# First cross-attention: key blocks interleaved with pairs of score rows, 64-row score matmuls, unrolled

**Profile.** How to read it: one execution, slowest core, us unless ns; L and a number is a source line. 1 busy time by engine, 2 the same in 40 slices (tenths; PEclk the granted TensorE clock), 3 DMA queues, 4 the chain that set the end, 5 groups by cost and what they waited for, 6 DMA issues and landing times.

```text
span 2573.4 us, 36415 instructions
## 1 busy us (share of the span) xinstructions
PE 2255.6 (88%) x13196; PEld 1339.7 (52%) x13196; DVE 1417.5 (55%) x2915; ACT 930.7 (36%) x1521; POOL 561.9 (22%) x204
## 2 busy tenths in 40 slices
PE   5999989899998987598899899799888787778998
PEld 3555555656555553244677577544344233346776
DVE  6465563746557369723354444503315879964554
ACT  2455363635536354110254355310122443421222
POOL 3143342615344210000000000000001079930000
PEclk9999999999999998798799899899999578988999
DMA  4020120202011022100566366536940000005653
GB/s 184 1 78 29 51 78 1 79 2 78 28 52 53 1 83 82 65 1 4 229 252 238 136 257 258 205 126 218 361 173 6 0 0 0 1 4 197 223 217 114
DMA packets 54224, 267.89 MB, mean 104 GB/s; under 512 B 5249, under 2 KB 21889, under 8 KB 40753
## 3 DMA queue, kind: packets, MB, share of 16 engines
q1 hardware_dynamic: 54064, 265.76, 28.4%
HBM read 264.70 MB, written 1.05 MB: 103 GB/s over the span
## 4 chain that ended last, share of the span: by engine, by line
PE 68%; DVE 10%; issue 10%; ACT 4%; POOL 4%; DMA 2%; SPq 1%; DVEq 0%; POOLq 0%; ACTq 0%
PE ps L402 40%; PE ps L660 11%; PE ps L648 3%; PE ps L668 2%; POOL arena L1372 2%; PE ps L478 2%; PE ps L687 2%; POOL arena L1383 2%; DVE wbuf L1500 1%; PE ps L840 1%; PE ps L806 1%; DMA arena<-in_ctxT 1%; DMA wbuf<-in_ctx 1%; PE ps L413 1%; PE ps L935 1%
## 5 line engine op out<-in xcount | busy, mean ns | idle before, releaser
L402 PE MATMUL ps<-wbuf,arena 128*128 128x512 f16 (+4 forms) x2464 | 498.5, 356 | 29.1 <-DVE hn L1544 24.2
L402 PE MATMUL ps<-arena,wbuf 128*128 128x400 f16 (+2 forms) x1920 | 441.8, 390 | 27.6 <-issue 13.8
L402 PEld LDWEIGHTS ps<-wbuf,arena 128*128 128x128 f16 (+2 forms) x2464 | 230.4, 107 | 280.0 <-issue 42.6
L402 PEld LDWEIGHTS ps<-arena,wbuf 128*128 128x128 f16 (+1 forms) x1920 | 222.9, 117 | 234.8 <-issue 110.3
L660 PE MATMUL ps<-arena,wbuf 128*128 128x128 f32 x2368 | 281.0, 281 | 20.3 <-issue 20.3
L660 PEld LDWEIGHTS ps<-arena,wbuf 128*128 128x128 f32 x2368 | 274.4, 196 | 41.7 <-issue 41.7
L1500 DVE SCALAR_TENSOR_TENSOR arena<-ps,arena 128x512 f16<-128x512 f32 (+1 forms) x256 | 142.0, 587 | 213.4 <-ACT arena L994 212.4
L1332 POOL TENSOR_SCALAR arena<-arena,cols 128x1601 f32<-128x1601 f32 x32 | 138.9, 4340 | 492.3 <-DVE small L1533 490.1
L1500 DVE SCALAR_TENSOR_TENSOR wbuf<-ps,wbuf 128x400 f16<-128x400 f32 (+3 forms) x256 | 138.2, 579 | 137.6 <-ACT wbuf L994 136.6
L994 ACT ACTIVATE arena<-ps 128x512 f16<-128x512 f32 (+1 forms) x256 | 122.1, 516 | 245.9 <-PE ps L402 207.9
L994 ACT ACTIVATE wbuf<-ps 128x400 f16<-128x400 f32 (+3 forms) x256 | 119.6, 513 | 229.0 <-PE ps L402 220.0
(11 more groups left out here) (285 smaller groups left out, 3207.6 us busy)
## 6 DMA issues: line engine op xcount, KB each, us to landing
wbuf<-in_wC SPq DMA_DIRECT2D x22, 2052.0 KB, 7.2
wbuf<-in_wC SPq DMA_DIRECT2D x22, 2048.0 KB, 7.3
wbuf<-in_wF SPq DMA_DIRECT2D x15, 2048.0 KB, 7.6
wbuf<-in_ctx SPq DMA_DIRECT2D x48, 512.0 KB, 9.8
wbuf<-in_ctxT SPq DMA_DIRECT2D x28, 800.5 KB, 4.4
arena<-in_ctxT SPq DMA_DIRECT2D x24, 800.0 KB, 11.9
wbuf<-in_wF SPq DMA_DIRECT2D x15, 1024.0 KB, 4.8
wbuf<-in_wB SPq DMA_DIRECT2D x12, 1024.0 KB, 9.2
```

The lines of the kernel that those rows point to most:

```text
L402: mm = nc.tensor.matmul(out(bank), a, b, start=(k == 0), stop=(k == len(pairs) - 1))
```

**Old kernel.**

- median of 3 runs: 2570.72 us (2569.22 to 2576.87)
- profiled execution: 2575.25 us, span 2573.4 us
- PE busy: 2255.6 us (88%)
- PEld / DVE busy: 1339.7 us (52%) / 1417.5 us (55%)
- ACT / POOL busy: 930.7 us (36%) / 561.9 us (22%)
- chain that ended last: PE 68%, DVE 10%, issue 10%, ACT 4%, POOL 4%

**Reference program.**

```python
# 8 batches, 64 latents, 1601 context rows, 16 heads of 32, D = 512
Q, K, V = norm(x) @ W_q.T, ctx @ W_k.T, ctx @ W_v.T         # by heads
scores = einsum('bhqd,bhkd->bhqk', Q, K) / sqrt(32)
scores = scores - slopes[h] * (qpos - kpos)                 # masked keys: -inf
e = exp(scores - max(scores))
attn = e / (1 + sum(e))
x = x + (attn @ V) @ W_o.T
# then: RWKV block, expert FFN, second cross-attention, Mamba block, expert FFN
```

**Change tried.** Keys, scores, transposes and weighing are interleaved by blocks of 128 key columns (one block holds the keys of two head pairs): while the keys of block o are made, the last scores of block o - 1 are finished and its two pairs transposed and weighed. The keys of the next batch's first block stand at the end of a batch. A score matmul reads 64 partitions, and the two pairs of a block go to two banks by turns. The queries are split into halves once for all batches; ScalarE copies each batch's blocks from them. GpSimd makes all eight biases, with a tensor_tensor against a broadcast slope. The next batch's context is staged and split by key chunk, not by channel block. The last value tile is one group of 512 columns, not four of 128. Weighed values have a bank of their own, taken out for two pairs at a time. The loop over batches is written out on all engines.

```diff
-                    return group(ringV, lambda k: ps[:, k, 0:hi - lo],
-                                 three([h[:, p, :] for h in a_Qbd], cut(a_KT, p // 2, lo, hi)))
+                    banks = [ringV.banks[(k + r) % 4] for r in range(2)]
+                    for m, (q, kt) in enumerate(three(a_Qbd, a_KT)):
+                        for r in range(2):
+                            rows_of = slice(S * r, S * (r + 1))
+                            mm = nc.tensor.matmul(ps[:, banks[r], 0:hi - lo], q[rows_of, o, :], kt[rows_of, o, lo:hi],
+                                                  start=(m == 0), stop=(m == 2))
+                            if m == 2:
+                                ringV.fill(mm)
...
-                def pairs(b):
-                    for p in range(6):
-                        turn_probs(b, p)
-                        if p:
-                            weigh_values(p - 1)
-                        for j in range(4):
-                            scores(p + 2, j)
+                def values(b):
+
+                    for i in range(KT_TILES):
+                        v_tile(i)
+                        if 4 <= i < 8:
+                            scores(b, 0, i - 4)
+                        if i in (9, 10):
+                            turn_probs(b, i - 9)
...
+                def keys(b, o):
+
+                    k_tile(b, o, 0)
+                    scores(b, o - 1, 3)
+                    k_tile(b, o, 1)
+                    k_tile(b, o, 2)
+                    turn_probs(b, 2 * o - 2)
+                    k_tile(b, o, 3)
+                    turn_probs(b, 2 * o - 1)
+                    scores(b, o, 0)
+                    weigh_values(b, 2 * o - 2)
+                    scores(b, o, 1)
+                    weigh_values(b, 2 * o - 1)
+                    scores(b, o, 2)
+
+                def next_keys(b):
+
+                    k_tile(b + 1, 0, 0)
+                    scores(b, 3, 3)
+                    k_tile(b + 1, 0, 1)
+                    k_tile(b + 1, 0, 2)
+                    turn_probs(b, 6)
+                    turn_probs(b, 7)
+                    weigh_values(b, 6)
+                    k_tile(b + 1, 0, 3)
+                    weigh_values(b, 7)
...
-                head(0, True)
-                with pe.Fori(1, B, 1) as b:
-                    with fillsV.loop(b, 1, B - 1, 60), fillsS.loop(b, 1, B - 1, 44):
-                        pairs(b - 1)
-                        head(b, False)
-                pairs(B - 1)
+                for b in range(B):
+                    values(b)
+                    first_keys(b)
+                    keys(b, 2)
+                    keys(b, 3)
+                    if b < B - 1:
+                        next_keys(b)
...
+                def bias(b, p):
+
+                    if 8 * b + p >= 2:
+                        pool.wait_ge(row_max, b * PAIRS + p - 1)
+                    nc.gpsimd.tensor_tensor(a_bias[:, p % 2, :], a_dist, col("slopes")[:, p:p + 1].broadcast_to([P, S2]),
+                                            ALU.mult).then_inc(bias_made[p % 2], 1)
...
+                for b in range(B):
+                    for p in range(2, 6):
+                        bias(b, p)
+                    if b < B - 1:
+                        ctx_lower(b + 1, 0)
+                    for p in (6, 7):
+                        bias(b, p)
+                    if b < B - 1:
+                        for j in (1, 2, 3):
+                            ctx_lower(b + 1, j)
+                        distances(b + 1)
+                        for p in range(2):
+                            bias(b + 1, p)
```

More of the change, by code:

```diff
@@ L187, in perceiver_kernel @@
         a_bias = ar.take(2 * S2, 2)
[L188 to L191, removed]
+        a_Qbd_all = ar.take(C * P)
+        a_Qbd = hi_lo(a_Qbd_all, C)
+        a_QT_all = ar.take(C * N)
+        a_QT = hi_lo(a_QT_all, C)
+        a_low = ar.take(2 * S, 2)
         a_KT = hi_lo(wbuf[:, 1, 0:C * S2], C)
@@ L454, in k_tile @@
                           [m for c in range(C) for m in three(cut(a_wk, c, P * o, P * (o + 1)), cut(a_ctx, c, lo, hi))])
+                    keys_at[o, j] = fillsA.n
                 def v_tile(i):
[L457 to L464, removed]
@@ L466, in scores @@
-                def scores(p, j):
-                    lo, hi = CHUNKS[j]
-                    return group(ringV, lambda k: ps[:, k, 0:hi - lo],
-                                 three([h[:, p, :] for h in a_Qbd], cut(a_KT, p // 2, lo, hi)))
+                    n = min(P, S2 - P * i)
+                    group(ringA, lambda k: ps[0:n, k, :],
+                          [m for c in range(C) for m in three(cut(a_ctx, c, P * i, P * i + n), cut(a_wv, c, 0, D))])
+                def scores(b, o, j):
+                    lo, hi = CHUNKS[j]
+                    if (o, j) == (0, 0):
+                        pe.wait_ge(qbd_made, 4 * (b + 1))
+                    pe.wait_ge(ringA.emptied, keys_at[o, j])
+                    k = fillsV.n
+                    if k >= 3:
+                        pe.wait_ge(ringV.emptied, k - 2)
+                    banks = [ringV.banks[(k + r) % 4] for r in range(2)]
[6 more added lines that the diff above has]
+                                ringV.fill(mm)
@@ L480, in turn_probs, with weigh_values @@
                         ring.fill(mm)
-                    turned_at[p] = [(ring, ring.fills.off + ring.fills.n) for ring in (ringS, ringV)]
+                    turned_at[p] = [(ring, ring.fills.n) for ring in (ringA, ringV)]
                 turned_at = {}
-                def weigh_values(p):
+                def weigh_values(b, p):
                     for ring, count in turned_at[p]:
                         pe.wait_ge(ring.emptied, count)
-                    bank = ringV.claim(pe)
+                    if p % 2 == 0 and 4 * b + p // 2:
+                        pe.wait_ge(heads_emptied, 4 * b + p // 2)
+                    at = P * (p % 2)
@@ new lines, in first_keys @@
+                def first_keys(b):
+                    for j in range(4):
+                        k_tile(b, 1, j)
+                        if j < 2:
+                            if j == 0:
+                                pe.wait_ge(ringA.emptied, fillsA.n - 1)
+                            weigh_values(b, j)
+                        else:
+                            scores(b, 1, j - 2)
+                    scores(b, 1, 2)
+                def keys(b, o):
[11 more added lines that the diff above has]
+                    scores(b, o, 2)
@@ new lines, in next_keys @@
+                def next_keys(b):
[8 more added lines that the diff above has]
+                    weigh_values(b, 7)
+                all_emptied(ringS)
+                for j in range(4):
+                    k_tile(0, 0, j)
@@ new lines, in stage_a @@
+                for b in range(B):
[5 more added lines that the diff above has]
+                        next_keys(b)
+                scores(B - 1, 3, 3)
+                pe.drain().then_inc(kt_free, 1)
+                turn_probs(B - 1, 6)
+                turn_probs(B - 1, 7)
+                weigh_values(B - 1, 6)
+                weigh_values(B - 1, 7)
+                pe.wait_ge(heads_emptied, 4 * B)
@@ L1005, in stage_a, with latents, k_tile, v_tile @@
                 for o in range(C):
[L1006 to L1010, removed]
+                    upper(ringS, takes, a_QT[0][:, o, :], whole, float(HD) ** -0.5)
+                def latents(b):
+                    for r in range(4):
+                        rows_of, at = slice(HD * r, HD * (r + 1)), S * (r % 2)
+                        nc.scalar.activation(a_Qbd_both[rows_of, :, :, at:at + S],
+                                             a_QT_both[rows_of, :, :, S * b:S * (b + 1)], ACT.Copy).then_inc(qbd_made, 1)
+                def k_tile(o, j):
+                    lo, hi = CHUNKS[j]
+                    upper(ringA, seenA, a_KT[0][:, o, lo:hi], lambda k: ps[:, k, 0:hi - lo], 1 / W_UP)
+                def v_tile(i):
+                    n = min(P, S2 - P * i)
+                    upper(ringA, seenA, a_Vparts[0:n, i, :, 0, :],
+                          lambda k: ps[0:n, k, :].rearrange("p (h n) -> p h n", h=PAIRS), 1 / W_UP)
                 def turn_probs(p):
                     for g in range(4):
-                        ring, side = ((ringS, takes), (ringV, seenV))[g % 2]
+                        ring, side = ((ringA, seenA), (ringV, seenV))[g % 2]
                         if g < 3:
@@ L1024, in exps @@
                                          accum_out=a_rs[:, p:p + 1]).then_inc(probs_made, 1)
[L1026 to L1068, removed]
-                        seenV.n += 5 if p else 4
-                        if p in (2, 4):
-                            odd_bias(b, p + 3)
-                        if more and p in SPLIT_AT:
-                            ctx_upper(b + 1, SPLIT_AT.index(p))
-                head(0, True)
-                with act.Fori(1, B, 1) as b:
```

(196 more changed lines are left out.)

173 lines of the change are left out of this document (62 added, 111 removed).

**After the run.** Run time stayed within half a per cent, down by 0.48%.

| | before | after |
|---|---|---|
| median of 9 runs each | 2575.18 us (2565.53 to 2584.96) | 2558.85 us (2554.53 to 2568.69) |
| ratio after / before | | 0.9952, 95% interval 0.9934 to 0.9970 |
| span of the profiled execution | 2573.4 us | 2566.9 us |

What follows compares the result with a forecast made beforehand. TensorE was taken to bound the first block, busy 113 of 120 us; savings less new waits bring a batch from 112.6 to some 104 to 106 us, about 57 us over eight batches: 2514 us, between 2462 and 2572.

Steps and rivals of the forecast that it cites:

- the forecast number: First block, one batch: about 112.6 us becomes some 104 to 106, about 7 us saved in each of eight batches.
- 7 us for VectorE's waits: Score turns in a batch: TensorE's waiting for VectorE to empty banks goes, about 1.2 us in each of six pairs.
- up to 5.4 for the loop: Batch loop of the first block: the loop's issue gaps go, up to 5.4 us of a batch.
- 8 for the scores: Scores of a batch: 16 us become 8 if the two halves of a score matmul run side by side.
- 0.5 for the last value tile: Values of a batch: four bank copies of the old last value tile fall away, half a microsecond.
- 6 to 10 of new waits: Biases of a batch's last block and the next batch's first: 3 to 5 us of waiting at each place.
- The halves side by side: Score matmuls: two halves on different array rows overlap, a batch's 16 us become 8; called likely, not certain.
- GpSimd's biases: Between blocks: GpSimd makes two biases, about 4.3 us each; TensorE's some 9 us of keys and transposes cover them.

**Why the prediction was wrong.**

It forecast faster, by 57 us; it was faster, by about 12 us.

**What failed: where the new waits were put.** The prediction allowed 3 to 5 us of waiting at each of two places: at the biases that GpSimd makes ahead of a batch's last pairs, and at those ahead of the next batch's first. TensorE waits at neither. It waits where the prediction did not look, at the third and fourth key tile of the next batch, for context rows that ScalarE and GpSimd split into upper and lower halves: 2.47 and 3.94 us, after which the fourth tile runs at half the clock and loses 1.6 us more. Neither engine was too slow: GpSimd stood idle 6.07 and 9.38 us for ScalarE's halves. ScalarE's instruction order has the third chunk of context behind a key tile that TensorE makes late, and the fourth behind the transposes of two pairs. With the two chunks taken earlier on ScalarE, and the fourth one's transfer issued ahead of the position loads, the kernel took 2503.24 us and a batch 104.1 to 105.1 us instead of 112.5. That is the main cause: this hand-over of the context from batch to batch ate about 8 us in each of seven batches, nearly all that the change had won in the loop. With ScalarE's order alone the kernel took 2521.98 us, with the transfer's alone 2558.06, as if nothing had been moved. The prediction had counted the operations of the hand-over on GpSimd, and not followed their inputs back through ScalarE's queue. The kernel before could hide the same work: its last part was ready at 599.7 us (596.45 plus 3.26), and the next batch's first key tile began at 600.77, with no wait in front of it.

```profile
596.45 3.26 POOL L1338 TENSOR_TENSOR arena<-wbuf,arena 128x1601 f16<-128x1601 f32 x1 [1.08 <-ACT arena L1000]
600.77 8.32 PE L402 MATMUL ps<-arena,wbuf 128*128 128x401 f16 x48
```

**The batch without that wait: the forecast number, by luck.** The prediction gave 104 to 106 us for a batch; with the hand-over mended it is 104.1 to 105.1. But the terms behind it were wrong one by one. As listed (7 us for VectorE's waits, up to 5.4 for the loop, 8 for the scores, 0.5 for the last value tile, against 6 to 10 of new waits) they come to about 100, and the rest was margin. Measured, the savings are some 8.5 us (112.9 to 104.4 as means of six) and not 21, and the waits for biases that were to eat the difference did not come.

**The halves side by side: right, and half the size.** The 16 us of scores in a batch were to become 8, 64 us in all. Two 64-row matmuls do share the time: a chunk of scores takes 0.62 us and not 1.02. But that is more than half, and about 0.1 us goes back in the tile ahead of each chunk. With score matmuls that read all 128 partitions the changed kernel took 2595.97 us, so the halves are worth 37 us of the kernel, of which the traces show about 28 inside the first block; a batch in the loop was 116.2 us and not 112.5, so 3.7 us and not 8. Without them the change would have been slower than the kernel before.

**VectorE's waits and the loop: right in direction, too large.** The kernel with the hand-over mended and score matmuls of 128 partitions has all of the interleaving and the unrolling and none of the halves; its batch is 108.3 us against 112.9 in the kernel before, so these are worth 4.6 us, not 7 and up to 5.4; no run takes the two apart. The trace of the kernel before could have said so: PE was idle for only 7 us of a stretch of 120 there, in sum. And the 5.4 us of the loop held its start twice. The window of one batch, 568.4 to 681, begins with one start of the loop and ends with the next: TensorE waits 2.76 us up to 568.41 and 2.64 us up to 680.66, so the loop costs about 2.7 us a batch.

```profile
568.41 1.64 PE L478 MATMUL ps<-cols,arena 128*128 128x128 f32 x13 [2.76 <-issue]
```

**GpSimd's biases: wrong price, right verdict.** The prediction took 4.3 us each, the price of the old tensor_scalar, and found that two of them fit; the new form takes 2.86. With the old form put back, the kernel with the hand-over mended took 2523.13 us and not 2503.24. By that trace GpSimd's order matters through the transfer that its work releases: TensorE's waits for scores did not change, and its waits for the exponentials behind that transfer rose from 11.7 to 20.0 us in five batches. That path is read from the waits, not tested by a run.

**What to carry to other kernels.**

When work for the next round is fetched inside a pipeline of in-order engines, follow each piece back through every queue that it passes: the piece is as late as the latest unrelated instruction ahead of it on any of them, even where all the engines have idle time. An instruction whose inputs come early belongs as early in its queue as the buffers allow, and moving only one link (here the transfer) can be worth nothing until the next link (ScalarE's place) moves too. After a rewrite, cut a period at the starts of its steps and look for the one with idle time: here one step of five held nearly all of it.

**What the runs showed of the hardware.**

The order of the two halves does not matter. Three matmuls on the lower 64 partitions followed by three on the upper took 0.62 us from start to start, as alternating ones did (0.61), and two were under way from the beginning. The Trainium skill ("TensorE: Matmul & The Clock Gate", Part 3, The mechanism) has matmuls of different row groups overlap, which the 0.62 us against 1.02 for 128 rows agree with. The same section of the Trainium skill also calls matmuls "strict FIFO, no reordering"; a second half that waited for the first three to start would have taken about 0.8 us or more by the 0.17 us from one 128-row matmul to the next, so here that does not hold as told.

Going between 128-row and 64-row matmuls costs about 0.1 us. A key tile in front of a 64-row chunk of scores takes 2.14 us, in front of a 128-row chunk 2.04. The Trainium skill ("TensorEngine Tiling (Array Packing)", Key Properties) says that a change of mode drains the engine, and the 0.1 us agree with that.

On GpSimd a tensor_tensor with a broadcast second operand is faster than a tensor_scalar with the same numbers: 2856 ns against 4340 for 128 x 1601 f32. The Trainium skill ("GPSIMD Engine Reference", 4.1 Engine selection) compares GpSimd with VectorE and calls it about twice as slow with two inputs and roughly at line rate with one; between the two forms on GpSimd itself the rows here have the order the other way.

TensorE's clock fell for about 4 us in each of the seven hand-overs of the changed kernel (0.50 to 0.66 over the 4 us behind the second wait). In the busy times by stretch (columns: stretch, us, busy time and instructions of PE, of its weight loads, of VectorE, ScalarE and GpSimd, then the granted clock, the DMA share and GB/s) it had been nearly idle for 4 us, and then got 0.60 and 0.55 of 2.4 GHz, as means of a stretch that is mostly at the 1.2 GHz level:

```profile
601.00:605.00 4.00, 0.07 (x2) 0.00 (x0) 0.69 (x2) 0.76 (x1) 3.17 (x2) 1.00 0.02 4
605.00:607.00 2.00, 1.99 (x8) 0.95 (x9) 0.00 (x0) 0.00 (x0) 2.00 (x1) 0.60 0.28 52
607.00:609.00 2.00, 2.00 (x13) 1.09 (x12) 0.00 (x0) 0.12 (x1) 2.00 (x1) 0.55 0.97 353
609.00:611.00 2.00, 2.00 (x30) 1.41 (x27) 0.58 (x1) 1.95 (x4) 1.93 (x2) 1.00 0.01 5
```

So a wait of 3.94 us cost 5.6: with the hand-over mended the wait is gone, the clock stays at 1.00 over the whole batch, and the key tile takes 2.20 us again, not 3.84.
